# One matmul for the state sums of both sub-chunks, and another order around it

## The chip, the cores and the metric

The kernel runs on one core of one Trainium2 chip. The metric is device time in microseconds (us) of one execution; lower is better. The engines are TensorE (PE; its weight loads are listed apart as PEld), VectorE (DVE), ScalarE (ACT), GpSimd (POOL) and SyncE (SP), which issues the transfers.

## What is computed

The input x has 16 images of 64 channels of 32 x 32. First a group norm and a two-dimensional cosine transform are added to x; then a second group norm and a state-space block (a gated scan over the 1,024 positions of an image) are added. The block, cut to what matters here:

```python
x = x + _L0_conv_ref(_gn(x))           # dct over both sides
...
zxbcdt = u @ in_proj_w.T               # z0, x0, z, xBC, dt
xconv = silu(conv_b + sum(xpad[:, k:k + L, :] * conv_w[:, k]))     # xs, Bm, Cm
def step(hstate, inp):
    xt, dtt, Bt, Ct = inp
    dA = jnp.exp(dtt * A)
    hstate = hstate * dA[:, :, None, None] + dtt[:, :, None, None] * xt[..., None] * Bt[:, None, None, :]
    y = jnp.einsum('bhpn,bn->bhp', hstate, Ct)
    return (hstate, y)
y = (y + D * xh) * silu(z)
y = y * rsqrt(mean(y * y) + EPS) * norm_w
out = concatenate([silu(z0) * x0, y]) @ out_proj_w.T
return out * s                         # s: squeeze-and-excitation gates of the mean of out
```

There are 4 heads of 16 channels and 32 state columns.

## The kernel before

The 16 images are worked in 8 pairs: the 128 partitions hold 64 channels of two images (b = 0, 1). Each engine has its own program, written out by hand; semaphores join them, so the order of the calls in each engine's program is the order on the chip. `step(n, p)` of each engine does the scan of pair n, and at the same time the norm, dct and projections of pair m = n + 1 and the end (y norm, out product, gates, result) of pair n - 1. The last pair has a hand-written sequence of its own behind the loop, since nothing follows it.

The 1,024 positions are cut into 8 chunks (CHUNKS) of 128, and each chunk into 2 sub-chunks of 64 (16 SUBS, 15 LINKS between them). Within a sub-chunk the scan is done with matmuls (diff, main_rows); between them a state of 32 columns per channel is carried. The stages that the change touches, in the order of TensorE's program:

- `y_squares(n - 1, s)`: a matmul that sums the squares of y over the channels, for half s of the positions. ScalarE's `y_rms` turns it into a factor, VectorE's `y_norm` multiplies it in (ystack), and `out_product` uses that.
- `norm`, `project_xbc`: statistics of the next pair's norm; the projection with the convolution, whose result ScalarE puts through silu into xbc (x, B and C in rows of one tile).
- `turn`: 16 transposes of xbc, positions on the partitions. ScalarE copies x and B of image 0 out of bank bb into xbt0 (768 columns in one instruction), VectorE those of image 1 out of fa into xbt1.
- `totals`: the decays of whole sub-chunks; ScalarE's `sums` takes their exponentials (ex, st_dec).
- `cb(n, b)`: products of C and B of one image into bank bb; VectorE copies image 0's out (cbs), ScalarE image 1's.
- `dct1`, `dct2`: the two matmul stages of the next pair's transform, with VectorE transposes (wt, ht, x) around them.
- `state(n, t)`: the sum over the 64 positions of sub-chunk t of x, decayed (xd2, from VectorE's `x_decayed`), times B, for every chunk and image, into `entering` in bank bsm. VectorE's `state` scans them along the sub-chunks (st) and transposes the result (st_t).
- `decay_to`, `diff`, `state_y`: decays from the state to each position (bsm, exponential by ScalarE's `decay_exp`), decays inside a sub-chunk, and the state times C into bank ba. state_y waits until ScalarE's `out_sum` has emptied that bank of pair n - 1's out product.

Of the kernel before, what the change touches and what calls it, by code (L numbers as in the profile page):

```python
# [45 lines left out]
TURNED = 96  # L46
TROW = (0, 32)
# [20 lines left out]
def later(m, by=1):  # L68

    return m >= by  # L70
# [17 lines left out]
def build(nc, x, const, weight, lrows, rrows, hrows, out):  # L88
# [3 lines left out]
    with ExitStack() as ctx:  # L92
# [51 lines left out]
        st_dec = sb("st_dec", [P, STATE, LINKS])  # L144
        st = sb("st", [P, STATE, LINKS])
# [20 lines left out]
        entering = bsm[:, 0:STATE * LINKS].rearrange("p (a k) -> p a k", k=LINKS)  # L166
# [14 lines left out]
        def turned_x(b):  # L181

            at = XROW[b] - TROW[b]
            return xbt[b][:, :, at:at + CH].rearrange("p k (h c) -> p k h c", h=HEADS)
# [6 lines left out]
        def by_head(t):  # L191
# [28 lines left out]
            sem(n) for n in ("t2_ready", "yg_ready", "ysq_ready", "yss_done", "yln_ready", "yr_ready", "yn_ready"))  # L220
        total_ready, totals_done, scanned = sem("total_ready"), sem("totals_done"), sem("scanned")
# [101 lines left out]
        def _(pool):  # L323
# [68 lines left out]
        def _(dve):  # L392
# [166 lines left out]
            def state(n):  # L559

                dve.wait_ge(zeroed, 1)
                dve.wait_ge(s_done, 2 * n + 2)
                dve.wait_ge(dec_ready, n + 1)
                nc.vector.tensor_tensor_scan(st[:, :, :].rearrange("p a k -> p (a k)"),
                                             st_dec[:, :, :].rearrange("p a k -> p (a k)"),
                                             bsm[:, 0:STATE * LINKS], 0.0, ALU.mult, ALU.add).then_inc(scanned, 1)
                dve.wait_ge(scanned, n + 1)
                nc.vector.transpose(st_t[:, :, :], st[:, :, :].rearrange("p a k -> p k a")).then_inc(st_ready, 1)
# [67 lines left out]
            def step(n, p, k):  # L636
# [62 lines left out]
            turn(PAIRS - 1)  # L699
            cb(PAIRS - 1)  # L700
            x_decayed(PAIRS - 1)
# [17 lines left out]
        def _(act):  # L719
# [25 lines left out]
            def sums(m):  # L745
# [5 lines left out]
                nc.scalar.activation(st_dec[:, :, 1:LINKS],  # L751
                                     total_ps[:, 1:LINKS].unsqueeze(1).to_broadcast([P, STATE, LINKS - 1]), ACT.Exp)\
# [19 lines left out]
            def turn(m):  # L772
                act.wait_ge(xt_done, 2 * m + 1)
                nc.scalar.activation(xbt[0][:, :, :],
                                     bb[:, :, :].rearrange("p a (k c) -> p (a k) c", c=P)[:, :, TROW[0]:TROW[0] + TURNED], ACT.Copy)\
                    .then_inc(xbt_ready, 1)
# [119 lines left out]
        def _(pe):  # L896
            pe.wait_ge(const_loaded, 16)
            mm = nc.tensor.matmul

            def norm(m, g):  # L900
# [10 lines left out]
            def dct1(m):  # L911
                pe.wait_ge(wt_ready, m + 1)
                pe.wait_ge(xbt1_ready, m)
# [75 lines left out]
            def cb(n, b):  # L989

                pe.wait_ge(ct_loaded[b], 16 * n + 16)
                pe.wait_ge(xbt_ready, n + 1)
# [7 lines left out]
            def state(n, t):  # L1000

                if t == 0:
                    pe.wait_ge(xd2_ready, 2 * n + 2)
                    pe.wait_ge(part_ready, n + 1)
                else:
                    pe.wait_ge(s_done, 2 * n + 1)
                r = slice(t * SUB, (t + 1) * SUB)
                for k in range(CHUNKS - t):
                    for b in range(2):
                        at = BROW[b] - TROW[b]  # L1010
                        last = mm(entering[(1 - b) * CH:(2 - b) * CH, :, 2 * k + t], xd2[r, b, k, :],  # L1011
                                  xbt[b][r, k, at:at + STATE], start=True, stop=True)
                last.then_inc(s_done, 1)
# [101 lines left out]
            def out_product(n, p, s):  # L1115
                if n == PAIRS - 2:
                    pe.wait_ge(se_exp, n)
                    pe.wait_ge(xbt1_ready, n + 2)
# [17 lines left out]
            def step(n, p):  # L1136
                m = n + 1
                project_xbc(n, 0)
                if later(n):
                    y_squares(n - 1, 0)  # L1140
                    y_squares(n - 1, 1)
# [3 lines left out]
                totals(n)  # L1145
                cb(n, 0)
                dct1(m)
                state(n, 0)
                cb(n, 1)
                state(n, 1)  # L1150
                diff(n, 0)
                diff(n, 1)
                dct2(m)
# [50 lines left out]
            totals(PAIRS - 1)  # L1204
            y_squares(PAIRS - 2, 0)
            y_squares(PAIRS - 2, 1)
            cb(PAIRS - 1, 0)
            state(PAIRS - 1, 0)
            cb(PAIRS - 1, 1)
            state(PAIRS - 1, 1)  # L1210
# [127 lines left out]
```

## Time and profile before

| | us |
|---|---|
| median of 3 runs | 368.59 |
| lowest, highest | 367.83, 370.8 |
| the profiled execution | 369.41 |
| its span, first to last instruction | 367.6 |
| TensorE busy in the span | 329.5 (90%) |
| VectorE, ScalarE, POOL busy | 258.0, 200.5, 94.1 |

The span is 1.8 us shorter than the execution's time. One step is about 40 us long. A float32 matmul is two records in the trace, so 16 matmuls are x32. In a timeline each row is a run of like instructions: its start, its length, the engine, the line and the tiles; idle time of the engine ahead of it and what ended that stand in brackets. The clock column (PEclk) is the granted TensorE clock as a share of 2.4 GHz: 0.50 is its other level, 1.2 GHz, and a value between is a mixture.

### The profile page before, as it was taken

What the parts mean: (1) busy time and instruction counts of PE and PEld (TensorE: products, weight loads), DVE (VectorE), ACT (ScalarE), POOL (GpSimd) and SP (SyncE); (2) the same over time, 40 slices, a digit from 0 to 9 for tenths busy, and PEclk for the clock granted to TensorE, in tenths of its full rate; (3) what the DMA queues carried; (4) which work ended last, traced back from release to release, by engine and by line L of the source; (5) the groups of instructions that cost most, each with busy time, mean ns of one, the idle gap of its engine ahead of it and who ended that gap; (6) DMA issues with size and microseconds to landing.
All of it is one profiled execution on the core that took longest, in us unless ns stands there. A gap on an engine that the chain in (4) does not pass through costs nothing. (4 is left out here: it accounts for less than half of the span.)

```text
span 367.6 us, 11448 instructions
## 1 busy us (share of the span) xinstructions
PE 329.5 (90%) x5008; PEld 190.9 (52%) x5008; DVE 258.0 (70%) x506; ACT 200.5 (55%) x329; POOL 94.1 (26%) x99
## 2 busy tenths in 40 slices
PE   2549989999999999999999999999999999979872
PEld 1124656456644656447554656465755755455530
DVE  3645577858956887667977888868797797645534
ACT  1014844667545954558555854676556845674331
POOL 2400036103520136003340136003520344020500
PEclk9858999999989997899999999999999999995966
DMA  8855121510260205402261105411250225020202
GB/s 278 183 122 136 36 65 29 148 29 13 61 173 17 62 24 119 115 14 85 61 140 50 54 33 119 114 33 65 62 118 14 84 61 117 16 85 2 61 0 114
DMA packets 21265, 28.58 MB, mean 78 GB/s; under 512 B 15328, under 2 KB 15328, under 8 KB 21216
## 3 DMA queue, kind: packets, MB, share of 16 engines
q1 hardware_dynamic: 21216, 27.86, 29.1%
q8 instruction: 39, 0.64, 0.7%
q14 instruction: 10, 0.08, 0.1%
HBM read 8.19 MB, written 4.19 MB: 34 GB/s over the span
## 5 line engine op out<-in xcount | busy, mean ns | idle before, releaser
L1080 PE MATMUL ba<-gmat,xdt 64*32 64x64 f32 x2048 | 42.3, 224 | 3.1 <-POOL gmat L362 0.7
L1080 PEld LDWEIGHTS ba<-gmat,xdt 64*32 64x32 f32 x2048 | 32.5, 109 | 23.8 <-issue 21.7
L348 POOL TENSOR_TENSOR xdt<-xbt,g_dt 128x256 f32<-128x256 f32 x32 | 22.1, 718 | 71.7 <-DVE xd L556 71.7
L334 POOL TENSOR_TENSOR gs<-gs,mhalf 128x1 f32<-128x1 f32 x16 | 8.8, 550 | 116.7 <-DVE gs L407 116.7
L959 PE MATMUL fa<-uu,conv_w 128*128 128x512 f32 x64 | 34.1, 614 | 0.0
L960 PE MATMUL fa<-uu,conv_w 128*128 128x512 f32 x64 | 32.6, 591 | 0.0
L769 ACT ACTIVATE xbc<-fa,wgt 128x512 f32<-128x512 f32 x32 | 21.8, 682 | 15.7 <-PE fa L960 15.6
L362 POOL TENSOR_TENSOR gmat<-gmat,cbs 128x512 f32<-128x512 f32 x16 | 20.3, 1269 | 34.0 <-ACT gmat L795 34.0
L734 ACT ACTIVATE u<-x,gs 128x1024 f32<-128x1024 f32 x8 | 9.9, 1241 | 33.2 <-DVE gs L412 33.2
L339 POOL TENSOR_TENSOR x<-x_in,x 128x1024 f32<-128x1024 f32 x7 | 16.5, 2360 | 33.1 <-DVE x L468 33.1
L607 DVE TENSOR_TENSOR ystack<-yg,ba 64x512 f32<-64x512 f32 x32 | 21.4, 669 | 3.2 <-ACT ba L814 2.7
L915 PE MATMUL fa<-wt,cst 128*128 128x512 f32 x32 | 17.5, 674 | 6.5 <-DVE wt L438 6.5
L1011 PE MATMUL bsm<-xbt,xd 64*64 64x32 f32 x480 | 17.7, 225 | 4.6 <-DVE xd L556 4.6
L795 ACT ACTIVATE bb<-bb 128x512 f32<-128x512 f32 x32 | 17.4, 581 | 8.1 <-PE bb L1068 8.0
L1011 PEld LDWEIGHTS bsm<-xbt,xd 64*64 64x64 f32 x480 | 15.9, 139 | 11.1 <-DVE xd L556 10.6
L587 DVE TENSOR_TENSOR gmat<-bb,cbs 128x512 f32<-128x512 f32 x32 | 21.0, 680 | 0.2
L357 POOL TENSOR_TENSOR td<-td,e_ch 128x512 f32<-128x512 f32 x16 | 20.8, 1303 | 0.0
L1030 PE MATMUL ba<-ct,st_t 32*32 32x64 f32 x480 | 18.0, 226 | 2.5 <-ACT o L818 2.5
L960 PEld LDWEIGHTS fa<-uu,conv_w 128*128 128x128 f32 x64 | 12.1, 189 | 15.4 <-issue 15.4
L921 PE MATMUL fa<-ht,cst 128*128 128x512 f32 x32 | 17.4, 671 | 2.6 <-DVE ht L460 2.6
L587 DVE TENSOR_TENSOR gmat<-fa,cbs 128x512 f32<-128x512 f32 x16 | 10.7, 667 | 11.9 <-ACT fa L795 11.9
L1113 PE MATMUL ba<-ysq,cst 128*128 128x512 f32 x32 | 16.5, 633 | 2.8 <-ACT ysq L806 2.8
(144 smaller groups left out, 728.3 us busy)
## 6 DMA issues: line engine op xcount, KB each, us to landing
uu<-u SPq DMA_DIRECT2D x32, 256.0 KB, 4.4
x_in<-in_x SPq DMA_DIRECT2D x8, 512.0 KB, 5.3
ystack<-mlp SPq DMA_DIRECT2D x16, 256.0 KB, 3.5
out<-res SPq DMA_DIRECT2D x8, 512.0 KB, 2.9
rrow<-in_rrows SPq DMA_DIRECT2D x4, 512.0 KB, 8.8
ct<-xbc SPq DMA_DIRECT2D x16, 128.0 KB, 2.3
wgt<-in_weight SPq DMA_DIRECT2D x1, 803.5 KB, 6.5
cst<-in_const SPq DMA_DIRECT2D x1, 520.0 KB, 4.6
```

The costliest lines, as they stand in the source:

```text
L348: nc.gpsimd.tensor_tensor(xdt[:, b, :, :, at:at + HDIM], turned_x(b)[:, :, odd::2, :], per_head(g_dt[:, :], b)[:, :, odd::2, :], ALU.mult)\
L357: nc.gpsimd.tensor_tensor(td[:, cols], td[:, cols], e_ch[:, cols], ALU.add).then_inc(td_ready, 1)
L362: nc.gpsimd.tensor_tensor(gmat[v][:, :, :, :], gmat[v][:, :, :, :], cbs[:, :, v, :].unsqueeze(2).to_broadcast([P, 2, HEADS, SUB]), ALU.mult)\
L587: nc.vector.tensor_tensor(gmat[v][:, :, :, :], diff_banks[v % 4].rearrange("p (b h i) -> p b h i", b=2, h=HEADS), cbs[:, :, v, :].unsqueez ...
L607: nc.vector.tensor_tensor(ystack[b][r, cols], yg[r, cols], ba[r, s, :], ALU.mult)\
L769: nc.scalar.activation(xbc[b][:, s * HALF:(s + 1) * HALF], fa[:, s, :], ACT.Silu, bias=W[f"convb{b}"]).then_inc(xbc_ready, 1)
L915: last = mm(fa[:, s, :], C["dct"], wt[:, s * HALF:(s + 1) * HALF], start=True, stop=True)
L959: mm(fa[:, s, :], conv_w[:, b, 0, :], uu[:, b, s * HALF + 2:s * HALF + 2 + HALF], start=True, stop=False)
L960: mm(fa[:, s, :], conv_w[:, b, 1, :], uu[:, b, s * HALF:s * HALF + HALF], start=False, stop=True)\
L1011: last = mm(entering[(1 - b) * CH:(2 - b) * CH, :, 2 * k + t], xd2[r, b, k, :], xbt[b][r, k, at:at + STATE], start=True, stop=True)
L1030: last = mm(ba[y_at:y_at + STATE, s, j * SUB:(j + 1) * SUB], st_t[r, q - 1, :], (ct if at == BROW[b] else xbc)[b][r, q * SUB:(q + 1) * SUB ...
L1080: last = mm(ba[r:r + 2 * HDIM, s, j * SUB:(j + 1) * SUB], xdt[steps, b, i, pair, odd * 2 * HDIM:(odd + 1) * 2 * HDIM], gmat[i][steps, b, 2 ...
```

## The change

1. The state sums of both sub-chunks of a chunk come from one matmul over all 128 positions. For this B is copied into a tile of its own, bt, with 2 x 32 columns per chunk: sub-chunk 0's rows fill the first 32 columns, sub-chunk 1's the second, and the rest is zeros, written once by POOL. So `state(n)` issues 16 matmuls of 128 rows and 64 columns instead of 16 and 14 of 64 rows and 32 columns, and the scan runs over 16 sub-chunks (512 elements) instead of 15 links (480).
2. The copies of `turn` become one of x (512 columns) and two of B (256 columns on 64 partitions), on ScalarE for image 0 and on VectorE for image 1. cb now waits for both copies of image 0, dct1 for those of image 1.
3. On VectorE x_decayed goes ahead of the copy of cb, and the state's scan ahead of the first y_norm. On TensorE the second y_squares goes from ahead of the norm to behind the totals, and dct2 goes between diff 0 and diff 1.
4. In the last pair TensorE does the totals behind both y_squares, both cb ahead of the state sums, and ten matmuls that nothing reads (`keep_busy`) in two places; ScalarE does exponentials 6 and 7 ahead of the out sum.

The core of the diff:

```diff
-        xbt = [sb(f"xbt{b}", [P, CHUNKS, TURNED]) for b in range(2)]
+        xbt = [sb(f"xbt{b}", [P, CHUNKS, CH]) for b in range(2)]
+        bt = sb("bt", [P, 2, CHUNKS, 2, STATE])
...
-        entering = bsm[:, 0:STATE * LINKS].rearrange("p (a k) -> p a k", k=LINKS)
+        entering = bsm[:, :].rearrange("p (a k t) -> p k t a", k=CHUNKS, t=2)
...
+            nc.gpsimd.memset(bt[:, :, :, :, :], 0.0)
             nc.gpsimd.memset(xdt[:, :, :, :, :], 0.0).then_inc(zeroed, 1)
...
             def turn(m):
 
+                dve.wait_ge(zeroed, 2)
                 dve.wait_ge(xt_done, 2 * m + 2)
-                nc.vector.tensor_copy(xbt[1][:, :, :],
-                                      fa[:, :, :].rearrange("p a (k c) -> p (a k) c", c=P)[:, :, TROW[1]:TROW[1] + TURNED])\
-                    .then_inc(xbt1_ready, 1)
+                turned = fa[:, :, :].rearrange("p a (k c) -> p (a k) c", c=P)
+                nc.vector.tensor_copy(xbt[1][:, :, :], turned[:, :, XROW[1]:XROW[1] + CH]).then_inc(xbt1_ready, 1)
+                for t in range(2):
+                    r = slice(t * SUB, (t + 1) * SUB)
+                    nc.vector.tensor_copy(bt[r, 1, :, t, :], turned[r, :, BROW[1]:BROW[1] + STATE]).then_inc(bt1_ready, 1)
...
                 turn(n)
+                x_decayed(n)
                 cb(n)
-                x_decayed(n)
                 dct2(m)
+                state(n)
                 if later(n):
                     y_norm(n - 1, 0)
-                state(n)
                 dct_out(m)
...
             out_sum(PAIRS - 2, 0)
-            main(PAIRS - 1, range(2, 6))
+            main(PAIRS - 1, range(2, 8))
             out_sum(PAIRS - 2, 1)
-            main(PAIRS - 1, range(6, 8))
...
+            def keep_busy(times):
+
+                for _ in range(times):
+                    mm(bb[:, 0, 0:P], C["ident"], C["ident"], start=True, stop=True)
...
-            def state(n, t):
-
-                if t == 0:
-                    pe.wait_ge(xd2_ready, 2 * n + 2)
-                    pe.wait_ge(part_ready, n + 1)
-                else:
-                    pe.wait_ge(s_done, 2 * n + 1)
-                r = slice(t * SUB, (t + 1) * SUB)
-                for k in range(CHUNKS - t):
+            def state(n):
+
+                pe.wait_ge(bt1_ready, 2 * n + 2)
+                pe.wait_ge(xd2_ready, 2 * n + 2)
+                pe.wait_ge(part_ready, n + 1)
+                for k in range(CHUNKS):
                     for b in range(2):
-                        at = BROW[b] - TROW[b]
-                        last = mm(entering[(1 - b) * CH:(2 - b) * CH, :, 2 * k + t], xd2[r, b, k, :],
-                                  xbt[b][r, k, at:at + STATE], start=True, stop=True)
+                        last = mm(entering[(1 - b) * CH:(2 - b) * CH, k, :, :], xd2[:, b, k, :], bt[:, b, k, :, :],
+                                  start=True, stop=True)
                 last.then_inc(s_done, 1)
...
             out_gates1(PAIRS - 2)
+            keep_busy(6)
             y_squares(PAIRS - 1, 1)
             out_gates2(PAIRS - 2)
+            keep_busy(4)
             out_product(PAIRS - 1, 1, 0)
```

TensorE's queue in a middle step, from the totals (L976) on, before: cb reads ct and xbc, dct1 reads wt, the state sums read xbt and xd, diff reads rrow and lrow, and L1124 is the out product.

```order
L976 MATMUL fsm<-total,cst 128x16
L996 MATMUL bb<-ct,xbc 64x64 x16
L915 MATMUL fa<-wt,cst 128x512 x2
L1011 MATMUL bsm<-xbt,xd 64x32 x16
L996 MATMUL bb<-ct,xbc 64x64 x16
L1011 MATMUL bsm<-xbt,xd 64x32 x14
L1068 MATMUL bb<-rrow,lrow 64x256 x8
L921 MATMUL fa<-ht,cst 128x512 x2
L1043 MATMUL bsm<-lrow,head_rows 64x448 x2
L1124 MATMUL ba<-ystack,out_w 64x512 x2
```

The same place in the changed kernel; its line numbers are some higher (L987 is the totals, L1018 the state sums).

```order
L987 MATMUL fsm<-total,cst 128x16
L1120 MATMUL ba<-ysq,cst 128x512
L1007 MATMUL bb<-ct,xbc 64x64 x16
L926 MATMUL fa<-wt,cst 128x512 x2
L1018 MATMUL bsm<-bt,xd 64x2x32 x16
L1007 MATMUL bb<-ct,xbc 64x64 x16
L1075 MATMUL bb<-rrow,lrow 64x256 x4
L932 MATMUL fa<-ht,cst 128x512 x2
L1075 MATMUL bb<-rrow,lrow 64x256 x4
L1050 MATMUL bsm<-lrow,head_rows 64x448 x2
L1131 MATMUL ba<-ystack,out_w 64x512 x2
```

One y_squares (ysq) has come in behind the totals, the two groups of state sums are one, and the second dct product (ht) has moved between two diffs.

VectorE's queue in the same step, from the turn's copy (xbt) to the second y norm (ystack), before: ht and x are transposes of the dct, st is the scan, st_t its transpose.

```order
L540 COPY xbt<-fa 128x768
L547 COPY cbs<-bb 128x512
L552 TENSOR_TENSOR g_dx<-g_dt,ex 128x64
L556 TENSOR_TENSOR xd<-xbt,g_dx 128x512 x2
L460 STREAM_TRANSPOSE ht<-fa 128x1024
L607 TENSOR_TENSOR ystack<-yg,ba 64x512 x2
L564 SCALAR_TENSOR_TENSOR st<-st_dec,bsm 128x480
L568 STREAM_TRANSPOSE st_t<-st 128x480
L468 STREAM_TRANSPOSE x_1<-fa 128x1024
L607 TENSOR_TENSOR ystack<-yg,ba 64x512 x2
```

The same place in the changed kernel.

```order
L542 COPY xbt<-fa 128x512
L545 COPY bt<-fa 64x8x32 x2
L555 TENSOR_TENSOR g_dx<-g_dt,ex 128x64
L559 TENSOR_TENSOR xd<-xbt,g_dx 128x512 x2
L550 COPY cbs<-bb 128x512
L460 STREAM_TRANSPOSE ht<-fa 128x1024
L567 SCALAR_TENSOR_TENSOR st<-st_dec,bsm 128x512
L571 STREAM_TRANSPOSE st_t<-st 128x480
L610 TENSOR_TENSOR ystack<-yg,ba 64x512 x2
L468 STREAM_TRANSPOSE x_1<-fa 128x1024
L610 TENSOR_TENSOR ystack<-yg,ba 64x512 x2
```

The copy of cb has moved behind xd, and the first y norm behind the scan and its transpose.

TensorE's queue in the last pair, from the totals to the decay products (L1043), before.

```order
L976 MATMUL fsm<-total,cst 128x16
L1113 MATMUL ba<-ysq,cst 128x512 x2
L996 MATMUL bb<-ct,xbc 64x64 x16
L1011 MATMUL bsm<-xbt,xd 64x32 x16
L996 MATMUL bb<-ct,xbc 64x64 x16
L1011 MATMUL bsm<-xbt,xd 64x32 x14
L1068 MATMUL bb<-rrow,lrow 64x256 x8
L1124 MATMUL fa<-ystack,out_w 64x512 x2
L1043 MATMUL bsm<-lrow,head_rows 64x448 x2
```

The same place in the changed kernel.

```order
L1120 MATMUL ba<-ysq,cst 128x512 x2
L987 MATMUL fsm<-total,cst 128x16
L1007 MATMUL bb<-ct,xbc 64x64 x32
L1018 MATMUL bsm<-bt,xd 64x2x32 x16
L1075 MATMUL bb<-rrow,lrow 64x256 x8
L1131 MATMUL fa<-ystack,out_w 64x512 x2
L1050 MATMUL bsm<-lrow,head_rows 64x448 x2
```

The totals have moved behind the two y_squares, and all 32 cb products stand ahead of the state sums.

## Rows read from the trace of the kernel before

**Rows 1.** The page: busy time and share; groups of instructions, and their idle time.
```profile
PE 329.5 (90%) x5008; PEld 190.9 (52%) x5008; DVE 258.0 (70%) x506; ACT 200.5 (55%) x329; POOL 94.1 (26%) x99
...
L334 POOL TENSOR_TENSOR gs<-gs,mhalf 128x1 f32<-128x1 f32 x16 | 8.8, 550 | 116.7 <-DVE gs L407 116.7
...
L1011 PEld LDWEIGHTS bsm<-xbt,xd 64*64 64x64 f32 x480 | 15.9, 139 | 11.1 <-DVE xd L556 10.6
```

**Rows 2.** Timeline of TensorE, a middle step: start, length, line, tiles, [idle before].
```profile
166.91 1.15 PE L996 MATMUL bb<-ct,xbc 128*64 128x64 f32 x32
167.99 1.98 PE L915 MATMUL fa<-wt,cst 128*128 128x512 f32 x4
170.31 1.12 PE L1011 MATMUL bsm<-xbt,xd 64*64 64x32 f32 x32 [0.34 <-DVE xd L556]
...
172.45 1.00 PE L1011 MATMUL bsm<-xbt,xd 64*64 64x32 f32 x28
...
176.07 1.02 PE L1124 MATMUL ba<-ystack,out_w 128*64 128x512 f32 x4
...
178.10 0.21 PE L1030 MATMUL ba<-ct,st_t 32*32 32x64 f32 x1 [0.42 <-ACT o L818]
...
198.87 1.88 PE L1113 MATMUL ba<-ysq,cst 128*128 128x512 f32 x4
```

**Rows 3.** Timeline of VectorE, the same step.
```profile
166.69 0.96 DVE L540 COPY xbt<-fa 128x768 f32<-128x768 f32 x1 [0.68 <-PE fa L985]
168.11 0.69 DVE L547 COPY cbs<-bb 128x512 f32<-128x512 f32 x1 [0.46 <-PE bb L996]
...
168.97 1.29 DVE L556 TENSOR_TENSOR xd<-xbt,g_dx 128x512 f32<-128x512 f32 x2
170.18 1.24 DVE L460 STREAM_TRANSPOSE ht<-fa 128x1024 f32<-128x1024 f32 x1
171.34 1.36 DVE L607 TENSOR_TENSOR ystack<-yg,ba 64x512 f32<-64x512 f32 x2
173.55 1.15 DVE L564 TENSOR_TENSOR_SCAN st<-st_dec,bsm 128x480 f32<-128x480 f32 x1 [0.85 <-issue]
174.74 0.99 DVE L568 STREAM_TRANSPOSE st_t<-st 128x480 f32<-128x480 f32 x1
...
199.22 0.21 DVE L399 BATCH_NORM_AGGREGATE mv<-stats 128x2 f32<-128x12 f32 x1
```

**Rows 4.** Timeline of TensorE, the last pair.
```profile
328.80 1.12 PE L1011 MATMUL bsm<-xbt,xd 64*64 64x32 f32 x32 [2.25 <-DVE xd L556]
...
354.39 2.07 PE L1113 MATMUL ba<-ysq,cst 128*128 128x512 f32 x2 [1.98 <-ACT ysq L806]
...
359.26 1.08 PE L1124 MATMUL ba<-ystack,out_w 128*64 128x512 f32 x4 [0.71 <-DVE ystack L607]
```

**Rows 5.** Stretches: length; busy PE, PEld, DVE, ACT, POOL; PEclk; DMA share; GB/s.
```profile
120.00:160.00 40.00, 38.91 (x618) 22.66 (x617) 30.13 (x57) 23.42 (x41) 10.69 (x10) 0.91 0.28 74
...
330.00:340.00 10.00, 9.36 (x156) 6.11 (x158) 5.36 (x8) 4.19 (x9) 1.04 (x2) 0.54 0.01 3
350.00:360.00 10.00, 7.31 (x80) 2.91 (x78) 4.85 (x10) 3.98 (x8) 0.08 (x1) 0.66 0.00 0
```

**Rows 6.** Timeline of ScalarE, the middle step.
```profile
165.69 0.81 ACT L774 ACTIVATE xbt<-bb 128x768 f32<-128x768 f32 x1 [0.18 <-PE bb L985]
166.52 1.28 ACT L832 ACT_TABLE_LOAD   x1
```

**Rows 7.** Timeline of ScalarE, the last pair.
```profile
324.51 0.54 ACT L751 ACTIVATE st_dec<-fsm 128x448 f32<-128x448 f32 x1
...
331.11 0.60 ACT L781 ACTIVATE cbs<-bb 128x512 f32<-128x512 f32 x1 [2.53 <-PE bb L996]
```

**Rows 8.** The chain of work that ended last: start, length, engine, tile, line.
```profile
345.38 0.69 ACT x_in L818 x2
```

More of the change, by code:

```diff
@@ L45 @@
 XROW, BROW, CROW = (0, 64), (64, 32), (96, 0)
-TURNED = 96
-TROW = (0, 32)
 GMATS = CHUNKS
@@ L139, in build @@
         rrow = sb("rrow", [DROWS, HEADS, UNITS, CHUNK], BF16)
-        xbt = [sb(f"xbt{b}", [P, CHUNKS, TURNED]) for b in range(2)]
+        xbt = [sb(f"xbt{b}", [P, CHUNKS, CH]) for b in range(2)]
+        bt = sb("bt", [P, 2, CHUNKS, 2, STATE])
         xdt = sb("xdt", [P, 2, CHUNKS, HEADS // 2, 4 * HDIM])
         xd2 = sb("xd2", [P, 2, CHUNKS, CH])
-        st_dec = sb("st_dec", [P, STATE, LINKS])
-        st = sb("st", [P, STATE, LINKS])
+        st_dec = sb("st_dec", [P, STATE, SUBS])
+        st = sb("st", [P, STATE, SUBS])
         st_t = sb("st_t", [P, LINKS, STATE])
@@ L181, in turned_x @@
         def turned_x(b):
-            at = XROW[b] - TROW[b]
-            return xbt[b][:, :, at:at + CH].rearrange("p k (h c) -> p k h c", h=HEADS)
+            return xbt[b][:, :, :].rearrange("p k (h c) -> p k h c", h=HEADS)
         def per_head(t, b):
@@ L561, in state @@
                 dve.wait_ge(zeroed, 1)
-                dve.wait_ge(s_done, 2 * n + 2)
+                dve.wait_ge(s_done, n + 1)
                 dve.wait_ge(dec_ready, n + 1)
@@ L565, in state @@
                                              st_dec[:, :, :].rearrange("p a k -> p (a k)"),
-                                             bsm[:, 0:STATE * LINKS], 0.0, ALU.mult, ALU.add).then_inc(scanned, 1)
+                                             bsm[:, :], 0.0, ALU.mult, ALU.add).then_inc(scanned, 1)
                 dve.wait_ge(scanned, n + 1)
-                nc.vector.transpose(st_t[:, :, :], st[:, :, :].rearrange("p a k -> p k a")).then_inc(st_ready, 1)
+                nc.vector.transpose(st_t[:, :, :], st[:, :, 0:LINKS].rearrange("p a k -> p k a")).then_inc(st_ready, 1)
             def state_y(n, s):
@@ L699, in _ @@
             turn(PAIRS - 1)
+            x_decayed(PAIRS - 1)
             cb(PAIRS - 1)
-            x_decayed(PAIRS - 1)
             y_norm(PAIRS - 2, 0)
@@ L750, in sums @@
                 act.wait_ge(totals_done, m + 1)
-                nc.scalar.activation(st_dec[:, :, 1:LINKS],
-                                     total_ps[:, 1:LINKS].unsqueeze(1).to_broadcast([P, STATE, LINKS - 1]), ACT.Exp)\
+                nc.scalar.activation(st_dec[:, :, 1:SUBS],
+                                     total_ps[:, 1:SUBS].unsqueeze(1).to_broadcast([P, STATE, SUBS - 1]), ACT.Exp)\
                     .then_inc(dec_ready, 1)
@@ L772, in turn @@
             def turn(m):
+                act.wait_ge(zeroed, 2)
                 act.wait_ge(xt_done, 2 * m + 1)
-                nc.scalar.activation(xbt[0][:, :, :],
-                                     bb[:, :, :].rearrange("p a (k c) -> p (a k) c", c=P)[:, :, TROW[0]:TROW[0] + TURNED], ACT.Copy)\
-                    .then_inc(xbt_ready, 1)
+                turned = bb[:, :, :].rearrange("p a (k c) -> p (a k) c", c=P)
+                nc.scalar.activation(xbt[0][:, :, :], turned[:, :, XROW[0]:XROW[0] + CH], ACT.Copy).then_inc(xbt_ready, 1)
+                for t in range(2):
+                    r = slice(t * SUB, (t + 1) * SUB)
+                    nc.scalar.activation(bt[r, 0, :, t, :], turned[r, :, BROW[0]:BROW[0] + STATE], ACT.Copy)\
+                        .then_inc(bt0_ready, 1)
             def cb(n):
@@ L912, in dct1 @@
                 pe.wait_ge(wt_ready, m + 1)
-                pe.wait_ge(xbt1_ready, m)
+                pe.wait_ge(bt1_ready, 2 * m)
                 for s in range(2):
@@ L991, in cb @@
                 pe.wait_ge(ct_loaded[b], 16 * n + 16)
-                pe.wait_ge(xbt_ready, n + 1)
+                pe.wait_ge(bt0_ready, 2 * n + 2)
                 for q in range(SUBS):
@@ L1117, in out_product @@
                     pe.wait_ge(se_exp, n)
-                    pe.wait_ge(xbt1_ready, n + 2)
+                    pe.wait_ge(bt1_ready, 2 * n + 4)
                 if s == 0:
@@ L1140, in step @@
                     y_squares(n - 1, 0)
-                    y_squares(n - 1, 1)
                 norm1(m)
@@ L1145, in step @@
                 totals(n)
+                if later(n):
+                    y_squares(n - 1, 1)
                 cb(n, 0)
                 dct1(m)
-                state(n, 0)
+                state(n)
                 cb(n, 1)
-                state(n, 1)
                 diff(n, 0)
+                dct2(m)
                 diff(n, 1)
-                dct2(m)
                 decay_to(n, 0)
@@ L1203, in _ @@
             turn(PAIRS - 1)
-            totals(PAIRS - 1)
             y_squares(PAIRS - 2, 0)
             y_squares(PAIRS - 2, 1)
+            totals(PAIRS - 1)
             cb(PAIRS - 1, 0)
-            state(PAIRS - 1, 0)
             cb(PAIRS - 1, 1)
-            state(PAIRS - 1, 1)
+            state(PAIRS - 1)
             diff(PAIRS - 1, 0)
```

1 line of the change is left out of this document (added).

## The prediction

> **What bounds the kernel now.** I read the page first, then the timelines of TensorE, VectorE and ScalarE over one middle step (160 to 200 us), then the last pair, and last the granted clock by stretch. TensorE is busy for 90% of the span [rows 1], so what its queue holds, and what that queue waits for, sets the time. A middle step shows where the queue is not full. From the first dct product at 167.99 to the first product of state_y at 178.10 there are two holes: 0.34 us ahead of the state sums, which wait for the VectorE product xd2, and 0.42 us ahead of state_y, which waits for ScalarE to empty the bank of the out product [rows 2]. Inside this stretch the state sums are issued in two parts, 1.12 and 1.00 us [rows 2]. Behind it the VectorE scan, which runs only when both parts are done, starts at 173.55 and its transposed result is ready at 175.73 [rows 3]. TensorE needs that result for the decay products and then starts the out product at 176.07 [rows 2].
>
> The last pair is different: nothing of a next pair fills its waits. TensorE stands 2.25 us ahead of the state sums, 1.98 us ahead of the last y_squares and 0.71 us ahead of the last out product [rows 4], and its clock is low: granted 0.54 in the ten us from 330 and 0.66 in the ten from 350, that is, mixtures of 2.4 and 1.2 GHz [rows 5]. The first fall came after the 2.25 us hole.
>
> **State sums in one pass.** Before, 30 matmuls of 64 rows and 32 columns (60 records, two each) take 1.12 + 1.00 us. After, 16 matmuls of 128 rows, 64 output partitions and 64 columns (32 records). No row shows this matmul with these operands, but cb is its twin: 128 rows, 64 partitions, 64 columns, partition halves alternating, 32 records in 1.15 us [rows 2]. Taken: 1.1 us, so 1.0 us less TensorE per pair. The lower bound is the pace of the old state sums, 32 records in 1.12 us, which is the same. The upper bound is that each record waits for its own weight load of 139 ns [rows 1], 32 x 139 = 4.4 us more; I take the first, because cb loads weights of the same shape and shows no such wait. The Trainium skill (TensorE: Matmul & The Clock Gate, The mechanism) says that a weight load overlaps running matmuls only where the row group differs; by that rule matmuls that all use 128 rows could not hide their loads. The trace disagrees: cb uses all rows and keeps 36 ns per record.
>
> **What pays for it: B copied apart.** Each turn was one copy of 768 columns and is now one of 512 and two of 256 on half the partitions. On VectorE 768 columns take 0.96 and 512 take 0.69 [rows 3]: 0.27 for 256 columns, 0.15 fixed, so the three end 0.4 us later. On ScalarE 0.81 [rows 6] and 0.60 [rows 7] give 0.21 and 0.18: the three end 0.36 later. Both lie ahead of xd2 (ScalarE's through its table load and the exponential ex). What covers them is the second y_squares, which moves from ahead of the norm to behind the totals: two y_squares take 1.88 us [rows 2], so norm, projection, transposes and totals run about 0.9 us earlier, and so do the two turns, while cb starts when it did. That needs the norm's statistics 0.9 earlier: they end at 199.43 [rows 3], TensorE now asks at 199.8. ScalarE's table load then starts at 166.0 instead of 166.52 [rows 6]. If that cover failed, xd2 would come 0.4 later than before. The extra memset is in a stretch where POOL waits for VectorE (116.7 us in all [rows 1]) and costs nothing; the two more columns of blocks in the scan (512 for 480) cost 0.08.
>
> **VectorE's new order.** xd2 no longer stands behind the copy of cb, so it runs from 167.8 to 169.1 instead of 168.97 to 170.26 [rows 3], bound by ex. TensorE ends dct at 169.9, goes straight into the state sums, and ends them at 171.0. VectorE does the cb copy until 169.7, the dct transpose (1.24) until 171.2, then the scan (1.23) and transpose (0.99) until 173.5: the state is ready 2.2 us earlier than at 175.73. The first y norm, 1.36 us [rows 3], is now behind it and ends at 174.8; before it had ended 3.4 us ahead of the out product. So the out product starts at 174.8 instead of 176.07, late by about 0.25 behind the decay product, and the first state_y follows it by the 2.03 us of before [rows 2]: 176.85 for 178.10. **Gain of a step: 1.25 us.** All that comes after (state_y, main products, projections of the next pair) hangs on these engines' queues in order and moves with it. Six steps with an earlier pair's norm give 7.5; the first step has no y norm in it, and dct, state, cb, one diff and dct2 follow each other: 1.5. Sum 9.0. Bounds: 1.7 a step (all of 1.0, 0.34 and 0.42) is 12; nothing, if the y norm is late by more than I think, is 0.
>
> **The last pair.** (a) xd2 ahead of the cb copy and both cb products ahead of the state sums remove the 2.25 us hole. In its place the second diff waits for ScalarE's copy of cb: the totals now stand behind both y_squares, so st_dec starts 1.0 later than 324.51 [rows 7], the two y norms' functions behind it too, and that copy ends at about 330.1 (before: 331.71 [rows 7]), while TensorE arrives at 328.9. A hole of 1.2: net 1.05 gained. (b) State sums: 1.0. (c) The slow stretch: granted 0.54 over ten us is 9.2 us at 1.2 GHz with TensorE busy 9.36 [rows 5]; at 2.4 GHz that work is 4.6 shorter. (d) From 350 6.8 us are slow; y_squares, 2.07 us there [rows 4], would take 1.0, and some of the neighbours less: 1.5. (e) ScalarE does the last two exponentials ahead of the out sum, which stood on the chain with 0.69 [rows 8]: 0.7. The ten filler matmuls (20 records of 128 columns, a quarter of y_squares' 0.47 at 2.4 GHz: 0.12 each) take 1.4 and 0.9 us, inside the waits of 1.98 and 0.71 plus what the clock gives back; at 1.2 GHz they double and push the end by up to 1.7. Sum of (a) to (e): 8.9 where the clock stays up. I take it that it falls once more for as long as the first time, since holes of 1.2 and, at the second decay product, some 0.7 remain: (c) is lost, **4.3 remain**.
>
> **Sum.** 369.41, the profiled execution's own time, less 9.0 and 4.3: 356.1. The median of the runs is 368.59, 0.8 lower than the profiled one; I stay at 356.
>
> **Rivals.**
> A. The clock stays at 2.4 GHz through the last pair: 369.41 - 9.0 - 8.9 = 351.5. For it: the longest hole is halved, and fillers stand where TensorE waited. Against it: clock falls also stand in full steps (granted 0.91 from 120 to 160 [rows 5]) where holes are 0.4. The Trainium skill (TensorE: Matmul & The Clock Gate, What's actually happening) has the low clock as the default that activity releases; by that rule the fillers help, and A is the result.
> C. More falls in the middle steps. At 0.91, 7.2 of 40 us ran at 1.2 GHz, which costs up to 3.6 [rows 5]; two more such falls, about 6 by less dense stretches: 362. For it: the change takes away nothing of what these steps did around their falls but small holes. Against: two holes of each step do shrink.
> D. The y norm takes the place of the wait removed: if scan or ex come 1.25 later than worked out, the out product starts at 176.07 as before and steps gain nothing; the last pair's 4.3 leave 365.1, no change. For it: the margin of 3.4 us of the first y norm is gone. Against: VectorE stood idle 0.85 us ahead of the scan [rows 3], which the new order uses.
> E. Slower: matmuls of 128 rows that wait for their loads, in the state sums of all eight pairs, 4.4 x 8 = 35 more than forecast: 391. It decides from 13.3 / 8 = 1.66 us per pair, or 86 ns per record instead of 34, on. Against: cb's 36 ns.
>
> **How the numbers follow.** Forecast 0.40, A 0.25, C 0.20, D 0.10, E 0.05. The time is the forecast's. The range 349 to 363 reaches from A with 2.5 us of further step gain to C; D and E are left out. This kernel's measurement tells about 1% from no change, 3.7 us: A, the forecast and C are faster (0.85), D is the same (0.10), E slower (0.05).
>
> **What would show it.** State sums of about 1.1 us per pair in 32 records (E: 2.7 or more). In a middle step, no hole ahead of them, a scan that starts 2 us earlier against cb, an out product that waits for the y norm by some 0.3, and a period about 1.25 shorter. In the last pair, xd2 no longer waited for, a wait of about 1.2 of the second diff for ScalarE's cb copy; the granted clock between 330 and the end tells the forecast from A. Wrong it would be if the period does not shrink, or if TensorE's state sums take more than cb.

## The result and the profile after

| | before | after |
|---|---|---|
| median of the runs, us | 368.21 (4 runs) | 356.57 (4 runs, 355.82 to 359.56) |
| span of the profiled execution | 367.6 | 354.7 |
| start of the first cb of step 0 | 43.96 | 43.64 |
| from there to the first cb of the last pair | 281.4 | 277.4 |
| from there to the end of the span | 42.2 | 33.6 |

The ratio is 0.9685, with a 95% interval from 0.9613 to 0.9757: faster, at the time that was forecast (356.0). Here and below a median is of all runs of a kernel, while a ratio compares only fast runs (within some 1.5% of the fastest of their kernel) with those of the kernel before, run beside it, so that it is not the quotient of two medians shown. The two terms of the sum are not as forecast: the steps gave 4.0 (forecast 9.0) and the last pair 8.6 (forecast 4.3).

The page after: TensorE's busy time and records, which answer to [rows 1], its clock in 40 slices of the span, and the group of the main products (line, engine, tiles, count | busy, mean ns of one | idle before).

```profile
PE 317.8 (90%) x4804; PEld 181.2 (51%) x4804; DVE 260.8 (74%) x522; ACT 203.9 (57%) x345; POOL 94.7 (27%) x100
PEclk9858999999969999999999999999969999999997
L1087 PE MATMUL ba<-gmat,xdt 64*32 64x64 f32 x2048 | 42.1, 228 | 3.2 <-issue 2.6
```

The groups by line show the weight loads of the merged matmul:

```profile
L1018 PEld LDWEIGHTS bsm<-bt,xd 128*64 128x64 f32 x256 | 8.1, 138 | 5.3 <-issue 5.3
```

TensorE is still busy for 90%, with 204 records fewer. In the clock row, past the start of the program and ahead of the last slice, only two slices are low: the 12th (97.5 to 106.4 us) and the 30th (257.2 to 266.0). A weight load of the merged matmul takes 138 ns, as long as one of the old [rows 1], and no record waits for it.

TensorE in a middle step after the change, to be held against [rows 2]:

```profile
162.25 1.15 PE L1007 MATMUL bb<-ct,xbc 128*64 128x64 f32 x32
163.33 1.98 PE L926 MATMUL fa<-wt,cst 128*128 128x512 f32 x4
165.24 1.15 PE L1018 MATMUL bsm<-bt,xd 128*64 128x64 f32 x32
...
170.18 1.08 PE L1131 MATMUL ba<-ystack,out_w 128*64 128x512 f32 x4 [0.19 <-DVE ystack L610]
...
172.25 0.21 PE L1037 MATMUL ba<-ct,st_t 32*32 32x64 f32 x1 [0.47 <-ACT o L825]
...
193.17 1.02 PE L1120 MATMUL ba<-ysq,cst 128*128 128x512 f32 x2
...
200.20 1.12 PE L1120 MATMUL ba<-ysq,cst 128*128 128x512 f32 x2
```

The state sums follow the dct with no hole. Counted from the start of cb, the out product begins at 7.93 (before 9.16) and waits 0.19 for the y norm; state_y begins at 10.00 (before 11.19) and still waits 0.47 for the bank. VectorE in that step, against [rows 3]:

```profile
163.13 1.29 DVE L559 TENSOR_TENSOR xd<-xbt,g_dx 128x512 f32<-128x512 f32 x2
164.46 0.69 DVE L550 COPY cbs<-bb 128x512 f32<-128x512 f32 x1
...
166.53 1.19 DVE L567 TENSOR_TENSOR_SCAN st<-st_dec,bsm 128x512 f32<-128x512 f32 x1
...
168.67 1.37 DVE L610 TENSOR_TENSOR ystack<-yg,ba 64x512 f32<-64x512 f32 x2
```

The scan starts 4.28 us behind cb; before it was 6.64. An undisturbed step, from cb to cb, is now 38.7 us (before 39.6 to 39.9); the first of the seven went from 38.4 to 37.4, the last, which runs into the last pair, from 39.4 to 38.0. But two of the seven are long, 42.5 and 42.7 (before 41.6 and 43.0). In each of them TensorE's queue has a hole that nothing in the profile explains:

```profile
96.71 0.41 PE L1087 MATMUL ba<-gmat,xdt 64*32 64x64 f32 x10
98.01 0.43 PE L1087 MATMUL ba<-gmat,xdt 64*32 64x64 f32 x6 [0.89 <-issue]
...
256.44 0.30 PE L1075 MATMUL bsm<-rrow,lrow 128*64 128x256 bf16 x2
257.65 0.30 PE L1075 MATMUL bsm<-rrow,lrow 128*64 128x256 bf16 x2 [0.91 <-issue]
```

The hole falls inside a group, between the 10th and the 11th of 16 like records, so no semaphore stands there. Behind the holes the granted clock is low; the last pair has it at its full level (stretches as in [rows 5]):

```profile
98.00:105.00 7.00, 6.99 (x135) 4.49 (x136) 2.12 (x6) 2.52 (x5) 3.27 (x3) 0.52 0.70 160
257.00:264.00 7.00, 6.35 (x127) 4.11 (x128) 2.81 (x9) 3.03 (x7) 3.64 (x3) 0.60 0.64 147
...
330.00:340.00 10.00, 8.51 (x330) 5.46 (x334) 4.81 (x9) 5.20 (x10) 5.01 (x4) 1.00 0.22 56
```

TensorE in the last pair, against [rows 4]:

```profile
322.98 1.10 PE L1018 MATMUL bsm<-bt,xd 128*64 128x64 f32 x32
...
325.99 0.41 PE L1075 MATMUL bb<-rrow,lrow 128*64 128x256 bf16 x4 [1.70 <-ACT cbs L788]
...
338.20 1.12 PE L1120 MATMUL ba<-ysq,cst 128*128 128x512 f32 x2 [1.40 <-ACT ysq L813]
...
342.56 1.13 PE L1120 MATMUL ba<-ysq,cst 128*128 128x512 f32 x2 [0.51 <-ACT ysq L813]
...
346.49 1.08 PE L1131 MATMUL ba<-ystack,out_w 128*64 128x512 f32 x4 [0.40 <-DVE ystack L610]
```

The 2.25 us hole ahead of the state sums is gone, the second diff waits 1.70, and y_squares takes 1.13 where it took 2.07.

### The profile page after: what moved, and what is told of

Read it like the earlier page. It is cut to its first block, busy times and chain, and to the rows that moved or that the text cites. A ratio compares the mean times of both kernels' runs of the same rounds, so it can differ in the third digit from the quotient of the medians.

```text
span 354.7 us, 11089 instructions
## 1 busy us (share of the span) xinstructions
PE 317.8 (90%) x4804; PEld 181.2 (51%) x4804; DVE 260.8 (74%) x522; ACT 203.9 (57%) x345; POOL 94.7 (27%) x100
## 4 chain that ended last, share of the span: by engine, by line
PE 71%; DVE 14%; ACT 7%; issue 5%; DMA 1%; POOL 1%; POOLq 0%; DVEq 0%; ACTq 0%
PE fa L970 8%; PE ba L1087 8%; PE fa L971 8%; PE fa L926 5%; PE fa L960 4%; PE ba L1120 4%; PE ba L1037 4%; PE ba L1131 4%; DVE ystack L610 3%; PE fa L950 3%; PE bb L1007 2%; DVE ht L460 2%; DVE st L567 2%; PE bb L996 2%; PE fa L996 2%
## 5 line engine op out<-in xcount | busy, mean ns | idle before, releaser
L802 ACT ACTIVATE bb<-bb 128x512 f32<-128x512 f32 x32 | 18.2, 585 | 10.7 <-PE bb L1075 10.5
L1037 PE MATMUL ba<-ct,st_t 32*32 32x64 f32 x480 | 16.6, 215 | 2.8 <-ACT o L825 2.8
L1007 PEld LDWEIGHTS bb<-ct,xbc 128*64 128x64 f32 x512 | 16.2, 138 | 4.8 <-issue 4.8
L808 ACT ACTIVATE td<-xbc,wgt 64x1024 f32<-64x1024 f32 x16 | 18.3, 1147 | 0.5
```

The costliest lines, as they stand in the source:

```text
L1007: last = mm(bb[t * SUB:(t + 1) * SUB, b, k * SUB:(k + 1) * SUB], xbc[b][:, steps], ct[b][:, steps], start=True, stop=True)
L1037: last = mm(ba[y_at:y_at + STATE, s, j * SUB:(j + 1) * SUB], st_t[r, q - 1, :], (ct if at == BROW[b] else xbc)[b][r, q * SUB:(q + 1) * SUB ...
```

## The experiments: which part carries it

**The merged matmul taken out.** All orders and copies as changed, the matmul in two parts again.

```diff
-                for k in range(CHUNKS):
+                for t in range(2):
+                    r = slice(t * SUB, (t + 1) * SUB)
+                    if t == 1:
+                        pe.wait_ge(s_done, 2 * n + 1)
...
-                        last = mm(entering[..., k, :, :], xd2[:, b, k, :], bt[:, b, k, :, :], ...)
+                            last = mm(entering[..., k, t, :], xd2[r, b, k, :], bt[r, b, k, t, :], ...)
```

> The state sums in two parts of 16 matmuls with 64 rows and 32 columns, one behind the other, from the same padded tile; order, scan of 512 and copies as changed. Theory M (the merged matmul saves its own TensorE time): state sums 2.1 us instead of 1.1 per pair, scan about 0.8 later, period 39.9 to 40.1 and time 363 to 365, so that nearly all of the steps' gain is the merged matmul. Rival O (the order of the queues gives the gain, the width little): period below 39.5, time below 360.

Measured 366.57 us, ratio 0.9886 [0.9820, 0.9952], with the 95% interval in brackets. The state sums take twice as long, in 64 records:

```profile
252.23 2.31 PE L1022 MATMUL bsm<-bt,xd 64*64 64x32 f32 x64
```

and an undisturbed step takes 40.0 us (40.3 with a hole of some 0.35), as theory M had it. Without the merge, the rest of the change brings some 1%, and none of it in the steps: from the first cb to that of the last pair this profile takes 284.6 us (before 281.4), from there to the end 36.4 (before 42.2).

**The merge alone.** The kernel before with the merged matmul and its copies, every order and the last pair as before.

```diff
-                state(n, 0)
+                state(n)
...
-                state(n, 1)
```

> The kernel before with the merged matmul of 128 rows and the copies that it needs alone: the orders of the steps and of the last pair, the exps and the y squares as before. Theory C (the parts need each other: merged sums come 1.15 us sooner, but the y squares then wait for the norm behind them): undisturbed steps of 39.2 to 39.5 us, the time 362 to 366. Rival M2 (the merged matmul brings nearly all by itself): steps of 38.7 to 39.0, the time 356 to 360.

Measured 368.52 us, ratio 0.992 [0.987, 0.997]: less than either theory gave it. An undisturbed step is 39.4 to 39.6, near theory C. Three rows, in which the line numbers are one higher than in the changed kernel, show why the sums, though 1 us shorter, bring so little there:

```profile
207.43 1.15 PE L1019 MATMUL bsm<-bt,xd 128*64 128x64 f32 x32 [0.27 <-issue]
...
210.22 0.41 PE L1076 MATMUL bb<-rrow,lrow 128*64 128x256 bf16 x4 [0.48 <-ACT cbs L788]
...
352.90 2.07 PE L1121 MATMUL ba<-ysq,cst 128*128 128x512 f32 x2 [2.00 <-ACT ysq L813]
```

The sums still have a hole ahead, the second diff now waits for ScalarE, and the last pair keeps its slow y_squares: 39.6 us from cb to the end. So neither half does it: the orders alone gave 1.1%, the merge alone 0.8%, both 3.2%. The undisturbed step says it without the long steps: 0.3 longer than 39.7 with the orders alone, 0.2 shorter with the merge alone, 1.0 shorter with both.

**The second y_squares back ahead of the norm.**

```diff
+                    y_squares(n - 1, 1)
...
-                if later(n):
-                    y_squares(n - 1, 1)
```

> In the steps the second y_squares stands beside the first again, ahead of the norm; all else as changed. In the changed kernel one y_squares alone costs 1.06 us of TensorE's queue behind the totals (200.20 to 201.25), where a pair cost 1.72 before. Theory C (the move is the cover for the longer turns): the turns and xd2 come 0.86 later against cb, the scan about 0.6 to 0.8 later, so the out product too; TensorE wins 0.2. Period 39.4 to 39.7 instead of 39.05, time 359 to 361. Rival S (cover not needed, the split only costs): period 38.8, time 355.

Measured 361.14 us, ratio 0.9768 [0.9702, 0.9833]: slower than the changed kernel by its median, but the two intervals overlap. The steps tell more: cb waits 0.18 for ScalarE's copies of B, the scan starts 4.78 behind cb (4.28 in the changed kernel), and the out product waits 0.57 for the y norm where the changed kernel has 0.19:

```profile
164.02 1.15 PE L1007 MATMUL bb<-ct,xbc 128*64 128x64 f32 x32 [0.18 <-ACT bt L782]
...
172.44 1.08 PE L1131 MATMUL ba<-ystack,out_w 128*64 128x512 f32 x4 [0.57 <-DVE ystack L610]
```

An undisturbed step is 39.2 us, 0.5 longer. So the move is what covers the extra copies, as the prediction had it, for about half a us a step; theory C, with 39.4 to 39.7, had put it higher.

**VectorE's order in the steps back.**

```diff
-                x_decayed(n)
                 cb(n)
+                x_decayed(n)
...
-                state(n)
                 if later(n):
                     y_norm(n - 1, 0)
+                state(n)
```

> The changed kernel with VectorE's order in the middle steps as it was: the copy of C times B ahead of the decayed x, and the first y norm ahead of the scan. Theory O (the order is worth something by itself): undisturbed steps of 39.0 to 39.3 us in place of 38.7, the time 358 to 360. Rival P (the order costs nothing, the merged matmul and the place of the y squares carry the steps): steps of 38.6 to 38.9, the time 355.5 to 357.5.

Measured 357.63 us, ratio 0.9672 [0.9590, 0.9755]: by the times it can't be told from the changed kernel. The steps tell more: the undisturbed ones are 39.07 to 39.08 us, 0.35 longer, with a hole of 0.39 ahead of each state sum. Theory O holds for the steps, by its lower end; over six steps that is 2 us, which in the profiled execution (span 354.9) one long step fewer makes up for.

**The last pair's order back, and its fillers out.**

```diff
-            x_decayed(PAIRS - 1)
             cb(PAIRS - 1)
+            x_decayed(PAIRS - 1)
...
+            totals(PAIRS - 1)
             y_squares(PAIRS - 2, 1)
-            totals(PAIRS - 1)
...
-            cb(PAIRS - 1, 1)
             state(PAIRS - 1)
+            cb(PAIRS - 1, 1)
```

> In the last pair TensorE's order (totals, y_squares, cb 0, state, cb 1) and VectorE's (cb copy ahead of xd2) as before; steps, fillers and ScalarE's order as changed. Theory H: a hole of 2.0 to 2.4 us stands again ahead of the state sums, the clock falls to 1.2 GHz soon behind it for some 10 us, and the last pair gives back about 2 us for the hole and 3 to 5 for the clock: 361 to 364. Rival (the clock in the last pair is chance, or depends on the state sums' new shape): the hole returns but the clock stays at 1.00: 357.5 to 359.

```diff
-            keep_busy(6)
...
-            keep_busy(4)
```

> The changed kernel without its ten filler matmuls in the last pair. In the changed kernel's profile the granted clock was 1.00 from 320 to 350 us, and the first filler runs at 340.4, so the slow stretch of before (330 to 341) cannot have gone because of the fillers. Theory H (the order of the last pair, which takes the 2.25 us hole away, keeps the clock up; the fillers matter at most for what follows them): granted clock 1.00 until 342 at least; the second half may lie between 1.00 (time as with fillers, 356 to 357) and a fall near 343, which makes the last y_squares 2.07 instead of 1.13 and the out products slower: at most 358.5. Theory F (fillers carry the gain of the last pair): the clock falls again in the last pair and the time goes up by 4 or more, to 360.5.

The old order measured 360.37 us, ratio 0.9704 [0.9631, 0.9778], without the fillers 356.91, ratio 0.965 [0.9599, 0.9701]: neither can be told from the changed kernel by its time. The first two fences are of the kernel with the old order (TensorE's timeline, then a stretch), the other two of the one without the fillers (a stretch, then TensorE).

```profile
329.85 1.15 PE L1018 MATMUL bsm<-bt,xd 128*64 128x64 f32 x32 [2.30 <-issue]
```
```profile
330.00:340.00 10.00, 8.79 (x272) 5.95 (x270) 8.61 (x13) 6.22 (x13) 4.45 (x6) 1.00 0.01 3
```
```profile
335.00:345.00 10.00, 7.59 (x76) 3.47 (x76) 3.41 (x6) 3.64 (x7) 0.00 (x0) 0.55 0.06 20
```
```profile
335.41 1.48 PE L1120 MATMUL ba<-ysq,cst 128*128 128x512 f32 x2 [1.21 <-ACT ysq L813]
...
340.95 2.08 PE L1120 MATMUL ba<-ysq,cst 128*128 128x512 f32 x2 [2.00 <-ACT ysq L813]
```

The old order brings the hole of 2.30 back, and the clock does not fall behind it, against theory H; from cb to the end it takes 34.9 us, 1.3 more than after. Without the fillers the clock falls behind a hole of 1.21 and the pair takes 37.3. But the lack of fillers cannot have begun that fall: the granted clock is 1.00 until 336.0 and 0.50 from 336.1 on, and the place where they stood comes only behind the record of L1137 at 338.68. So neither theory came out: the clock fell, and the time did not rise.

The other profiles agree. All four without fillers (before, the merge alone, this one, and the kernel before with late loads, below) have falls in the last pair. So have four of the ten with fillers (the matmul in two parts and, below, half a packet and the first two of the three with late loads), each ahead of the first filler. What differs is how long the low clock lasted behind the first of the pair's own y_squares: some 7 us in the three kernels with fillers that fell there, some 7, 10, 10 and 19 (to the end) in the four without. That speaks for the fillers as what ends a fall, but the times are equal: what they are worth stays open. So does what ScalarE's order in the last pair is worth, which was not run apart.

## The experiments: the two long steps

Queue q8 of the transfers is named "instruction": 39 packets before, 38 after, 40 with the matmul in two parts, of some 16 KB. Theory I was that the holes are TensorE waiting for its own instructions, which come in these packets. Tiny matmuls at the start, in a hole that TensorE has there, shift all that follows in that stream.

```diff
+            def shift_stream(times):
+                for _ in range(times):
+                    mm(bb[0:32, 0, 0:1], C["ident"][0:32, 0:32], C["ident"][0:32, 0:1], start=True, stop=True)
...
+            shift_stream(32)
```

> The changed kernel with 32 more tiny matmuls (32x32 weights, 1 column, with their weight loads 128 instructions) behind the first dct matmuls, in the 4.5 us hole that TensorE has there. Theory I: the holes of 0.9 us in TensorE's queue at 97.1 and 256.7, which the profile puts down to issue, are waits for TensorE's own instructions, which come in packets of 16 KB; 128 instructions of some 63 bytes are half a packet. Then the two holes of 0.9 go from their places or shrink below 0.5, others come at other places of the program, and the two long steps (42.5 and 42.7 us) are other ones. Rival: the holes belong to the work at these places; then they stay there with 0.8 to 1.2 us and the same two steps are long. Time by theory I 349 (no long step) to 361 (three of them), by the rival 356 to 358.

The other run has a second `shift_stream(32)` behind the second norm matmul of the start.

> The changed kernel with 64 of the tiny matmuls, 32 behind the first dct matmuls and 32 behind the second norm matmul of the start (256 instructions, about one packet). Theory I: the packets' borders fall on the same places of the program as in the changed kernel, so holes of about 0.9 us come back near the main matmuls of the same two steps, and the time is that of the changed kernel and 0 to 1 us more, 356 to 359. Rival (the places of the holes do not go by the count of instructions ahead of them): places other than those of the changed kernel, or the same in this run and in the one with half a packet alike.

Half a packet: 354.93 us, ratio 0.9598 [0.9511, 0.9686]; a whole one: 358.18, ratio 0.9672 [0.9582, 0.9761]. The holes over 0.7 us, first with half a packet, then with a whole one (all that there are):

```profile
177.23 0.30 PE L1087 MATMUL ba<-gmat,xdt 64*32 64x64 f32 x2 [0.89 <-issue]
```
```profile
98.90 0.43 PE L1087 MATMUL ba<-gmat,xdt 64*32 64x64 f32 x6 [0.90 <-issue]
...
258.59 0.30 PE L1075 MATMUL bsm<-rrow,lrow 128*64 128x256 bf16 x2 [0.93 <-issue]
```

Half a packet moves the holes: those at 97 and 257 are gone, another is at 177. A whole packet puts them back on the very records of the changed kernel (the last 6 of that group of 16; the last 2 of that diff), with steps of 42.6 and 42.7. Theory I holds.

The packets of q8 in the traces say so too. In the changed kernel the packet ahead of the first hole landed at 96.60, that ahead of the second at 256.28, and TensorE went on 1.41 and 1.37 us after them. The profiles of all kernels have 35 holes of 0.25 us or more marked "issue" behind the first cb, those ahead of the state sums left out. Each ends 1.2 to 1.6 us after a packet has landed, and counted in TensorE's records of matmuls, weight loads and semaphores, each has 193 or 194 more than a multiple of 256 ahead of it. With half a packet the clock fell in the last pair (35.7 us), fillers and all.

Place alone doesn't say why these packets are late. In the changed kernel SyncE issues two loads of ystack, 256 KB each, at 93.1 and 93.6. First the three us ahead of the hole in the transfers' queues (share of 16 engines), then the us of the hole:

```profile
q1 hardware_dynamic: 156, 0.51, 68.9%
q8 instruction: 1, 0.02, 1.8%
```
```profile
DMA packets 4, 0.01 MB, mean 12 GB/s; under 512 B 1, under 2 KB 1, under 8 KB 4
```

In the hole itself next to nothing moves. Theory L: the packet comes late because of the loads ahead of it. So they were moved, in the changed kernel, in that with half a packet, and in the kernel before:

```diff
-                stack(n)
                 shift(m)
+                stack(n)
```

> The changed kernel with SyncE's two loads of ystack (mlp, 256 KB each) behind the four loads of uu in each step, in place of ahead of them; nothing else. Theory L: TensorE's next 16 KB of instructions come late because the ystack loads, issued 3 to 4 us ahead of the holes, keep all 16 DMA engines 0.9 busy until just before them. Then the holes of 0.9 us near 97 and 257 go or shrink below 0.4, the steps behind them lose their low clock (42.5 and 42.7 become 38.7 to 39.1), and the time is 349 to 352. Rival I alone (where the packets end decides, whatever the loads do): the holes stay at 0.8 to 1.2 us, two steps stay at 42 to 43, the time 355.5 to 358. By both the later loads cost nothing, as their rows are read first in the next step's out product.

> The kernel with half a packet of tiny matmuls at the start, and the ystack loads behind the uu loads. Theory L: no hole of over 0.4 us in the steps, all of them 38.7 to 39.1, the time 349 to 352, as without the tiny matmuls. Rival I alone: a hole of 0.9 stays near 177 as with half a packet alone, one or two steps of 40 to 41.5, the time 353.5 to 356.

> The kernel before the change, with the ystack loads behind the uu loads alone. Theory L: its holes of 0.35 and 0.25 us at 101 and 143 go, its two long steps (41.6 and 43.0) become 39.7, the time 363.5 to 366. Rival (its long steps have another cause, or the change alone makes the kernel touchy): holes and long steps stay, the time 368 to 370.

All three expectations missed: 389.35, 389.84 and 401.58 us, ratios 1.062 [1.054, 1.070], 1.0622 [1.0532, 1.0712] and 1.0841 [1.0729, 1.0953]. The loads empty the one buffer mlp, and VectorE writes it again in the same step; its group by line in the changed kernel with late loads:

```profile
L534 DVE TENSOR_TENSOR mlp<-z0s,fa 128x512 f32<-128x512 f32 x8 | 5.5, 689 | 28.2 <-DMA ystack<-mlp 26.9 <-PE fa L955 1.2
```

TensorE in that kernel, at the place of the first hole:

```profile
103.20 0.31 PE L1087 MATMUL ba<-gmat,xdt 64*32 64x64 f32 x6 [0.36 <-issue]
```

26.9 us of waits that the expectation, which looked only at the readers of ystack, had left out. The hole on the same record did shrink from 0.89 to 0.36, and that at 257 was gone. In the other two the holes at 177, and at 101 and 143, were gone as well; with half a packet one of 0.65 stood at 194. So mlp was given two buffers:

```diff
-        mlp = sb("mlp", [P, LEN])
+        mlp = [sb(f"mlp{i}", [P, LEN]) for i in range(2)]
...
-                dve.wait_ge(mlp_loaded, 32 * m)
+                if m > 1:
+                    dve.wait_ge(mlp_loaded, 32 * (m - 1))
```

> The changed kernel with the ystack loads behind the uu loads, and mlp in two buffers by turns, so that VectorE no longer waits 4.2 us a step for the late loads. Theory L (the ystack loads delay TensorE's instructions): the hole of 0.9 us near 97 shrinks to 0.4 as with the late loads alone, or goes, that at 257 goes, no step is over 40, the time 349 to 352. Rival I alone: holes of 0.8 to 1.2 at the places of the changed kernel, two steps of 42 to 43, the time 355 to 358. A third way: the late loads delay instructions at another place, with holes and long steps there, 352 to 357.

Measured 350.99 us (349.54 to 355.44), ratio 0.9522 [0.9470, 0.9575] to the kernel before: faster than the changed kernel, whose interval begins at 0.9613. Its clock row on the page, and in TensorE's timeline the largest hole that is left in the steps:

```profile
PEclk9999999999999999999999999999999999999997
```
```profile
101.19 0.63 PE L941 MATMUL fsm<-u,wgt 128*32 128x256 f32 x5 [0.65 <-issue]
```

The holes at 97 and 257 are gone, the clock stays up until the last slice, and the steps are 38.7 to 38.8 but for one of 39.9. The hole at 101.2 is another matter: its packet set out at 98.33, ahead of the first load of uu (99.44). The second buffer was not run alone; in the changed kernel no write of mlp waits for a load (the 7.4 us ahead of that same group end on TensorE and ScalarE), so by itself it would take no such wait away.

That the packet waits behind the loads shows in when it sets out. Counted from the record 256 ahead of the one at the first hole, that was after 2.90 us in the changed kernel, at 95.72, when the data of the loads had been moving for 1.5 us; its own transfer took 0.88. With the loads late and two mlp it was after 1.66, with no load moving. In the run with VectorE's old order, which has no hole near 97 either, it was after 1.34: there the packet set out at 97.01, just as the data of the loads began to move. The queues in the last two, from 94 to 96 us and from 97.0 to 97.2 (in the first q1 moves nothing):

```profile
q8 instruction: 1, 0.02, 3.1%
```
```profile
q1 hardware_dynamic: 10, 0.04, 89.6%
q8 instruction: 1, 0.02, 39.8%
```

How loads and packets share the queues is not shown.

## Why the prediction came out as it did

The total was right by luck: two errors in it cancelled, 5.0 us too much for the steps and 4.3 too little for the last pair.

- *State sums*: 32 records in 1.15 us, as worked out from cb. Rival E, matmuls that wait for their loads, is excluded: 36 ns per record where it needed 86.
- *Steps, forecast 9.0*: the mechanism is as described (scan 2.36 earlier against cb, out product waits 0.19 where 0.25 was forecast, state_y 1.19 earlier where 1.25 was), but the term was mis-sized; 4.0 were measured. First, moving y_squares was costed at nothing: by the starts of what follows, two in one go hold TensorE for 1.72 us, apart for 0.86 and 1.05, so a middle step gains 1.0, not 1.25. The last of the seven, behind which the two stay together, gained 1.4. Second, the first step gained 1.0, not 1.5; its decay product waits 0.94 for ScalarE's exponential (before 0.64). Without disturbance that makes 1.0 + 5 x 0.98 + 1.4 = 7.3. Third, the larger part: the forecast took the long steps as given, and they grew. Against 39.7, those of before cost 1.9 + 3.3 = 5.2, those of after, against 38.7, 3.8 + 4.0 = 7.8. That leaves 4.7, and holes of 0.28 and 0.40 in two other steps are the rest. This is half of rival C: not more falls in the steps (two before, two after), but costlier ones.
- *Last pair, forecast 4.3*: the step failed by which the clock falls once more for as long as the first time, because holes of 1.2 and 0.7 remain. The clock stayed at 2.4 GHz until 350.5, and the pair gave 8.6, rival A's 8.9 within 0.3. The reason given there was wrong too: holes of 1.70 and 1.40 were there and the clock did not fall, nor did it behind 2.30 with the old order. Why it stayed up is not shown; with the same order and the same fillers it fell behind 1.40 with half a packet. The Trainium skill (TensorE: Matmul & The Clock Gate, What's actually happening) has the low clock as the default, which activity releases. The traces agree as far as the ends of the falls go (some 7 us with fillers, 7 to 19 without); the times of the two kernels don't tell.
- *Hole of the second diff*: 1.70, not 1.2. Counted from cb, TensorE got there after 3.2 us (forecast 3.5), and the copy that it waits for ended after 4.9 (forecast 4.7).
- *Rival D* fell: the out product waits 0.19, not 1.25.

## What to carry to other kernels

Where a change shortens a stage, ask what keeps the next engine from using it: here the merged matmul and the new orders gave 0.8% and 1.1% apart, and 3.2% together. Read holes marked "issue" inside a group of like matmuls as late instructions: see whether a packet of the instruction queue landed just before their end and which large transfers were moving ahead of it, and try those in a stretch of long matmuls, with every buffer that they free doubled if need be. And before moving a load, list who writes its source next, not only who reads its target.

## What was not expected of the hardware

- A burst of small matmuls can run out of instructions: holes of 0.9 us, which come back on the same record when 256 instructions (one packet of about 16 KB by the counts of queue q8) are put ahead, and leave it when 128 are.
- Such a hole cost far more than itself: 0.9 us of waiting, then a granted clock of 0.52 and 0.60 over seven us, together 3.8 to 4.0 us per step. Behind each of the 14 such holes of 0.7 us or more in all profiles the clock fell.
- The length of a hole didn't decide whether the clock fell: in the kernel before it fell at holes of 0.35 and 0.25 us, behind 1.70 in no kernel, behind 2.25 to 2.30 in three kernels (before, before with late loads, the merge alone) and not with the old order, and behind 1.21 in one kernel and not in two others.
- Matmuls that use all 128 rows (cb, the merged state sums) kept 36 ns per record with weight loads of 138 ns.
